# Another order of score tile 5 and maximum 6 in the second half of an attention slot

### What is the reference?

```python
h = _layernorm(x) * (1 + ca) + sa                     # x: 8 batches, 1024 rows, 256 columns
x = x + ga * attn(h, w_qkv, w_o)                      # 16 heads of 64
h = _layernorm(x) * (1 + cb) + sb
x = x + gb * ffn(h, ...)                              # 8 experts, each takes its 512 best tokens

def attn(inputs, w_qkv, w_o):
    proj = einsum('bpv,havn->bhapn', inputs, w_qkv)
    q, k, v = proj[:, :, 0], proj[:, :, 1], proj[:, :, 2]
    attn = softmax(einsum('bhqn,bhkn->bhqk', q, k) / 8)
    out = einsum('bhqk,bhkn->bhqn', attn, v)
    return einsum('bpi,ij->bpj', out.transpose(0, 2, 1, 3).reshape(b, p, h * n), w_o)
```

### What was edited?

On TensorE score tile 5 moves ahead of maximum 5 and the last weighted sum, and maximum 6 ahead of the values. On VectorE the reduction of maximum 6 moves ahead of the low half of the values. In slots that normalise the next batch, the steps of that work keep their order but sit at other places on ScalarE and GpSimd, and GpSimd scales the last two pairs of heads in two places instead of one.

```diff
@@ gpsimd
-                    if g > 0 and j == 4:
-                        scale_pair(g - 1, 2)
-                        scale_pair(g - 1, 3)
-                    if next_norm(g) and j == 4:
-                        norm_low(next_norm(g), 0)
-                        norm_low(next_norm(g), 1)
-                    if next_norm(g) and j in (5, 6):
-                        norm_low(next_norm(g), j - 3)
+                    if g > 0 and j in (4, 5):
+                        scale_pair(g - 1, j - 2)
+                    if next_norm(g) and j in (4, 5):
+                        norm_low(next_norm(g), j - 4)
+                    if next_norm(g) and j == 7:
+                        norm_low(next_norm(g), 2)
+                        norm_low(next_norm(g), 3)
@@ scalar
                 if values_second(g):
                     value_high(*values_second(g))
+                exp_tile(n + 5)
+                phi_tile(n + 5)
                 if next_norm(g):
                     norm_high(next_norm(g), 1)
-                exp_tile(n + 5)
-                phi_tile(n + 5)
@@ vector
                 if next_norm(g):
                     modulate(next_norm(g), 1)
+                if more:
+                    reduce_max(g + 1, 6)
                 if values_first(g):
                     value_low(*values_first(g))
...
                 if more:
-                    reduce_max(g + 1, 6)
                     reduce_max(g + 1, 7)
@@ tensor
                 if values_second(g):
                     values(*values_second(g))
+                scores(g, 5)
                 if more:
                     max_tile(g + 1, 5)
                 if g > 0:
                     weighted(g - 1, 3)
                 if next_norm(g):
                     turn_norm(next_norm(g), 1)
-                scores(g, 5)
+                if more:
+                    max_tile(g + 1, 6)
                 if values_first(g):
                     values(*values_first(g))
                 if next_norm(g):
                     turn_norm(next_norm(g), 2)
-                if more:
-                    max_tile(g + 1, 6)
                 scores(g, 6)
                 if more:
                     max_tile(g + 1, 7)
```

### What does the profiler show before the change?

The page is one execution under the profiler, slowest core; times in us unless marked ns, Lnnn a source line. Parts: engine busy times, 40 slices in busy tenths (PEclk is TensorE's granted clock), DMA queues, the critical chain, the costliest instruction groups (busy, mean ns, idle before and its releaser), DMA issues. The chain is left out here.

```text
span 3978.6 us, 77240 instructions
## 1 busy us (share of the span) xinstructions
PE 3468.1 (87%) x30155; PEld 2211.5 (56%) x30155; DVE 2289.9 (58%) x4535; ACT 2682.1 (67%) x2939; POOL 2855.1 (72%) x2134
## 2 busy tenths in 40 slices
PE   4888999999999999999999999999999999983687
PEld 2455555555555555555555655555555555552566
DVE  4555556555555565555555565555655556546564
ACT  2777777777777677776777777776776777760354
POOL 1687768887697768886797778886887768760464
PEclk7999999999999999999999999999999999995898
DMA  4211121211111121211112211212121111103253
GB/s 94 62 38 46 39 56 42 55 45 49 38 49 49 46 55 40 56 45 50 41 44 55 51 48 37 59 45 53 44 54 45 37 39 48 50 26 72 61 128 76
DMA packets 244243, 205.48 MB, mean 52 GB/s; under 512 B 65952, under 2 KB 238504, under 8 KB 243888
## 3 DMA queue, kind: packets, MB, share of 16 engines
q1 hardware_dynamic: 236208, 187.94, 18.8%
q0 software_dynamic: 7680, 12.72, 1.6%
HBM read 75.96 MB, written 23.39 MB: 25 GB/s over the span
## 5 line engine op out<-in xcount | busy, mean ns | idle before, releaser
L536 POOL TENSOR_TENSOR p_lo<-prob,p_hi 128x1024 f16<-128x1024 f32 x1020 | 2169.8, 2130 | 789.6 <-ACT p_hi L686 782.5
L680 ACT ACTIVATE prob<-st_ps,exp_scale 128x1024 f32<-128x1024 f32 x1024 | 1136.6, 1110 | 699.4 <-PE st_ps L1168 699.2
L823 DVE TENSOR_REDUCE row_max<-max_ps 128x1 f32<-128x512 f32 x2048 | 1305.2, 683 | 372.3 <-PE max_ps L1146 327.3
L686 ACT ACTIVATE p_hi<-prob 128x1024 f16<-128x1024 f32 x1024 | 1082.9, 1058 | 67.6 <-ACT prob L680 1.9
L1146 PE MATMUL max_ps<-k_hl,q_hh 128*128 128x512 f16 x2048 | 660.1, 384 | 287.0 <-DVE row_max L823 270.3
L1168 PE MATMUL st_ps<-q_lc,k_h 128*128 128x512 f16 x2048 | 637.7, 394 | 6.7 <-ACT q_lc L645 6.1
L1193 PE MATMUL pv_ps<-v_all,p_hi 128*128 128x129 f16 x8144 | 629.3, 220 | 9.0 <-DVE pv_inv L837 6.1
L1161 PE MATMUL st_ps<-q_hh,k_hl 128*128 128x512 f16 x2048 | 632.4, 391 | 0.0
L1193 PEld LDWEIGHTS pv_ps<-v_all,p_hi 128*128 128x128 f16 x8144 | 501.0, 98 | 132.8 <-DVE pv_inv L837 43.5
L1146 PEld LDWEIGHTS max_ps<-k_hl,q_hh 128*128 128x128 f16 x2048 | 199.5, 98 | 591.0 <-DVE row_max L823 429.6
L1202 PE MATMUL pv_ps<-v_all,p_lo 128*128 128x65 f16 x8144 | 413.3, 193 | 0.5 <-DVE p_lo L853 0.4
(11 more groups left out here) (258 smaller groups left out, 3390.8 us busy)
## 6 DMA issues: line engine op xcount, KB each, us to landing
q_hh<-qk_hi SPq DMA_DIRECT2D x512, 64.0 KB, 2.0
k_hl<-qk_hi SPq DMA_DIRECT2D x256, 64.0 KB, 1.9
k_h<-qk_hi SPq DMA_DIRECT2D x256, 64.0 KB, 2.0
k_hl<-qk_lo SPq DMA_DIRECT2D x256, 64.0 KB, 2.0
q_lc<-qk_lo SPq DMA_DIRECT2D x256, 64.0 KB, 2.1
w_sb<-in_L_ffn_w_dram SPq DMA_DIRECT2D x16, 1024.0 KB, 6.4
w<-w_dram SPq DMA_DIRECT2D x126, 128.0 KB, 2.3
xin<-in_L_attn_inputs_dram SPq DMA_DIRECT2D x8, 1024.0 KB, 6.2
```

The lines of the kernel that those rows point to most:

```text
L536: nc.gpsimd.tensor_tensor(p_lo[:, n % RP, :], prob[:, n % RB, :], p_hi[:, n % RP, :], ALU.subtract).then_inc(plo_ok, 1)
L680: nc.scalar.activation(prob[:, n % RB, :], st_ps[n % 2][:], ACT.Exp, scale=exp_scale[:, 0:1]).then_inc(exp_ok, 1)
L686: nc.scalar.activation(p_hi[:, n % RP, :], prob[:, n % RB, :], ACT.Copy).then_inc(phi_ok, 1)
L823: nc.vector.tensor_reduce(row_max[:, i, h:h + 1], max_ps[:, half_cols(h)], AX.X, ALU.max).then_inc(max_red, 1)
```

### What were the times without the change?

| | |
|---|---|
| time, median of 3 runs | 3973.91 us (3961.49 to 3978.27) |
| profiled execution: time, span | 3980.32 us, 3978.6 us |
| granted TensorE clock, mean | 0.946 |
| TensorE matmul busy | 3468.1 us (87%) |
| GpSimd busy | 2855.1 us (72%) |
| ScalarE busy | 2682.1 us (67%) |
| VectorE busy | 2289.9 us (58%) |

### Did it help?

Change in run time: -8.7%.

| | before | after |
|---|---|---|
| time, median of 4 runs each | 3976.09 us | 3629.48 us (3625.21 to 3633.43) |
| ratio of the times | | 0.913 (95% interval 0.9096 to 0.9163) |
| profiled execution: span | 3978.6 us | 3623.9 us |
| granted TensorE clock, mean | 0.946 | 0.969 |
| TensorE matmul busy | 3468.1 us | 3302.8 us |

The time fell by 346.6 us, 20.5 us more than the lower end of the range allowed. The spans differ by 354.7 us. TensorE's idle time is smaller by 189.4 us of that, and its busy time by 165.3 us, although it runs the same 30155 matmuls. Busy time falls in two ways: matmuls that follow each other at once overlap (a pair of halves takes 0.59 us, one alone 0.39), and each takes less time where the clock is higher.

The account below looks back on a forecast made before the run. TensorE was taken to set the pace, idling mostly ahead of the row-maximum matmuls. Removing 330 us, less 70 us of returning waits and 20 to 30 us for GpSimd, gave net about 230 us: 3745 us, range 3650 to 3860.

Parts of the forecast that it names:

- What is removed: TensorE's waits: about 0.4 + 0.2 at maximum 5, 1.8 + 0.4 at maximum 7; 2.8 us in about 117 slots, 330 us.
- What comes back through waits for VectorE and ScalarE: Reduction 7, head transposes of even slots, output projection and row of maxima still wait: 0.6 us a slot, 70 us.
- What comes back through GpSimd: GpSimd, busy 21.4 us of a 27 us slot, exceeds a 24.5 us slot where normalisation work falls: 20 to 30 us.
- The early exp of score tile 5: On ScalarE, exp starts early, but its half-precision copy still waits for the last weighted sum: little gain there.
- The clock: Strongest way to a slower result: denser TensorE work lowers 0.97 to about 0.86, over 300 us, near 4030; slower 0.07.

### Why was the prediction right in its direction and wrong in its size?

The main cause is the one that was forecast, the new order. TensorE, which sets the pace, no longer idles ahead of the maximum matmuls (the raw scores whose row maxima VectorE reduces): 287.0 us before, 18.1 us after. With the gap ahead of maximum 7 filled by matmuls that nobody reads, the old order ran at about the same clock as the new one (0.968 and 0.969) and took 3893.95 us, the new one 3629.48 us. About 265 of the 347 us are thus the order. The rest is TensorE's clock, which the idle gaps had brought down: filling the gap and changing nothing else took the old order from 3981.04 to 3893.95 us, 87 us.

- **What is removed** (forecast 330 us, as 2.8 us in each of 117 slots). Idle time ahead of the maxima fell by 268.9 us. The busy time of the same matmuls fell by 46.1 us (660.1 to 614.0), of which 2.4 us are the clock (657.7 with the gap filled) and the rest the halves of a maximum that no longer run apart. The spans of the two kernels of equal clock leave some 35 us more, a remainder that no single row shows; matmuls next to a closed gap overlap again, which is its likely source. In all 347 us: right, a little low.
- **What comes back through waits for VectorE and ScalarE** (forecast 70 us, as 0.6 us a slot). The output projection idles 34.5 us more, the transposes of heads 29.3 us, the row of maxima 5.5 us (0.4 to 5.9): 69 us. The places were right; the 0.6 us was worked out from no row, so that its size fits is in part luck.
- **What comes back through GpSimd** (forecast 20 to 30 us). TensorE waits 6.0 us in all for p_lo, the low part of the exp that GpSimd makes. GpSimd has slots with more work than the new slot holds (26.1 us of work in the slot of head 8, which lasts 25.1 us), but in the next one it catches up (22 of 25.0 us). Mis-sized by some 20 us.
- **The early exp of score tile 5**, from which ScalarE was to gain little as its f16 copy still waits for the last weighted sum: wrong, though the total hid it. With score tile 5 early and maximum 6 left behind the values the kernel took 3708.65 us, 272 us under the kernel before, where 75 to 105 had been expected of it. The copy does wait for the last weighted sum, but that ends sooner than the tile's exp began before (exp at 2012.80, copy at 2014.01 in the old slot, last weighted sum done at 2011.90), so ScalarE reaches the values earlier and VectorE behind it: VectorE's wait for the high half of the values fell from 399.2 to 203.9 us in that kernel. With maximum 6 ahead of the values alone it took 3752.87 us, 228 us less. The two halves add up to 500 us and together bring 347: both end nearly all falls of the clock, about 87 us that the sum counts twice, and both shorten the same gap.
- **The clock**: this is the step that failed. The sum of the forecast has no term for it. It stood in the prediction only as the way to the other side, denser work bringing the granted clock from 0.97 down to about 0.86 and the time up to 4030 us (over 300 us on 3745 would be more than 4045). It rose instead, from 0.97 to 1.00 over 2000 to 3000 us. The profile held the sign: before, one gap ahead of maximum 7 was followed by 4 us of busy matmuls at a mean clock of 0.57, and there were 62 such falls in the attention stage, 7 after. Filling the gap of the old order brought 87 us; an idle stretch of 2.35 us put into the new order cost 120 us more empty than filled.

In sum: forecast 330 - 70 - 25, about 230 us. Measured on the spans, which differ by 354.7 us: 347 removed, less 69 and 6 and 4 more of small waits, 268 us for the order, and 87 us for the clock. The order alone would have left the time near 3712 us, inside the range; the time left the range because the term for the clock was missing, and had the wrong sign where it was spoken of. Taken off the forecast, its 87 us give 3658 us, inside the range as well.

The Trainium skill describes this in "TensorE: Matmul & The Clock Gate", section "A second HAM failure mode: psum-queue depth-cycling": short idle times between groups of matmuls can make the clock swing between its two levels, and the cost shows in the throughput and not in the median matmul. The trace agrees: the median score matmul took 379 ns before and after, and the mean 394 ns against 381.

Not tried alone: the small moves on ScalarE and GpSimd. Those in the slots that normalise the next batch touch seven slots, which last 27.55 us each before and 27.37 after, 1.2 us in all, so the gain does not lie there. GpSimd's scaling of the last pair of heads sits later in every slot; TensorE did not wait for it in the kernel before (0.0 us of idle time ahead of the transposes), so it had little to give.

### What carries over to other kernels?

Where the engine that sets the pace is TensorE and its granted clock is below 1, price an idle gap at its length and at the slower matmuls behind it. Here 117 gaps of about 1.8 us cost 87 us on top of themselves, and with gaps of 0.95 us nearly all of the falls were gone (9 left of 62), so shortening a gap can save as much of the clock's cost as closing it. To price the clock's share, fill the gap with matmuls that nobody reads: that leaves the waits as they are. When one engine waits for a second that waits for a third, moving the first link earlier (the score tile that ScalarE needs, 272 us alone) can open the wait as well as reordering the last (maximum 6 and its reduction, 228 us alone).

### What did the runs show of the hardware?

- Idle stretches of about 1.8 us, one in each 27 us, brought 62 falls of TensorE's clock from 2.4 to 1.2 GHz in 3450 us. Stretches of 2.35 us brought 75 falls and a mean clock of 0.936; with the gap shortened to 0.95 us there were 9, in the changed kernel 7. Not every gap is followed by a fall: of the two gaps that end at 2043.81 and 2069.24 us, both of 1.79 us by the trace, only the second was. A fall made a slot of 26.0 us about 1.6 us longer.
- Filling a gap with 8 matmuls that do nothing useful (1.73 us) made the kernel 2.1% faster (0.9761 to 0.9816), with the same waits behind it.
- Denser work on TensorE, busy 967.71 us of 1000, did not lower the clock: 1.00 as the mean of that stretch, with two falls in it, on one core.
